# Router work of two images in turn, and expert choice by two maxima, in a Mamba, attention and expert kernel

## The diff under test

The 16 tiles are split by image. In every engine's list the norms, router, slot numbers and scatters of image 0 (which takes only its own `h`) stand ahead of those of image 1; tokens 0 to 1,023 are transposed and their sums begun while the scan's last steps run. Both norms of image 0 come from one set of moments. The two experts are found by a maximum, a mask and a second maximum on the logits, with a key for ties; the two weights and the images' shares are computed by tanh of half a difference, not by exp and a division. Cut to its core (`choose`, `number`, `slot_counts`, and the order of the lists):

```diff
...
-            pool.wait_ge(slots_known, 2)
-            pool.wait_ge(norm_dve, NT)
-            pool.wait_ge(norm_act, NT)
-            for c in range(2):
-                for n in range(NT):
-                    if c and n % 4 == 0:
-                        pool.wait_ge(copied, n // 4 + 1)
-                    pool.indirect_dma_start(
-                        slots[:, :], bass.IndirectOffsetOnAxis(ap=slot_i[:, NT * c + n:NT * c + n + 1], axis=0),
-                        rows[c][:, n, :], None).then_inc(s_scatter, 16)
+            for g in range(NI):
+                pool.wait_ge(slots_known, g + 1)
+                pool.wait_ge(norm_dve, NORM_DVE["xn", g])
+                pool.wait_ge(norm_act, NORM_ACT["xn", g])
+                for c in range(2):
+                    for n in range(HT * g, HT * g + HT):
+                        if c and n % 4 == 0:
+                            pool.wait_ge(copied, n // 4 + 1)
+                        pool.indirect_dma_start(
+                            slots[:, :], bass.IndirectOffsetOnAxis(ap=slot_i[:, NT * c + n:NT * c + n + 1], axis=0),
+                            rows[c][:, n, :], None).then_inc(s_scatter, 16)
...
+            root(0)
+            first_norm(0)
+            root(1)
+            second_norm(0)
             empty_out(UNITS - 1)
-
...
+            empty_turned((1, 3), 0, h_turned, hT, h_out)
+            empty_turned((5, 6), 0, xn_turned, xnT, xn_out)
+            root(2)
+            first_norm(1)
+            act.preload_act_table_set("exp_and_others")
+            empty_turned((1, 3), 1, h_turned, hT, h_out)
+            tanh((4, 0), 0)
+            tanh((2, 5), 1)
+            copy_rows(0)
+            act.wait_ge(share_wanted, 1)
+            act.activation(share_th, share, ACT.Tanh, scale=0.5).then_inc(share_taken, 1)
+            act.wait_ge(shares_known, 2)
+            for n in range(HT // 2, HT):
+                act.activation(t_tok[:, HT + n, :], t_tok[:, HT + n, :], ACT.Identity, bias=u_shift[:, n:n + 1],
+                               scale=u_scale[:, n:n + 1]).then_inc(t_scaled, 1)
+            root(3)
+            second_norm(1)
+            empty_turned((2, 5), 1, xn_turned, xnT, xn_out)
+            copy_rows(1)
...
+            act.preload_act_table_set("gelu_and_others")
+            for g in range(NI):
+                act.activation(v[g]["th"], v[g]["gap"], ACT.Tanh, scale=0.5).then_inc(weighed, 1)
...
+            def choose(g, raw):
+
+                w, s = pick[g], v[g]
+                lg, eq, full = w["logit"].rearrange(by_ne, e=NE), w["same"].rearrange(by_ne, e=NE), [P, HT, NE]
+                dve.wait_ge(logits_made, g + 1)
+                dve.wait_ge(s_moe, 16 * 2)
+                link_all(0)
+                link(dve.tensor_tensor(lg, raw.rearrange("p (n e) -> p n e", e=NE), s["sq"].unsqueeze(2).to_broadcast(full), ALU.mult))
+                link(dve.tensor_tensor(lg, lg, br_sb[:, :].unsqueeze(1).to_broadcast(full), ALU.add))
+                for c in range(2):
+                    largest, chose = s["best"][:, HT * c:HT * c + HT], w["picked"][:, EN * c:EN * c + EN]
+                    link(dve.tensor_reduce(largest, lg, AX.X, ALU.max))
+                    link(dve.tensor_tensor(eq, lg, largest.unsqueeze(2).to_broadcast(full), ALU.is_equal))
+                    dve.wait_ge(sort_const, 9)
+                    link(dve.tensor_tensor(w["same"], w["same"], key, ALU.mult))
+                    link(dve.tensor_reduce(s["top"], eq, AX.X, ALU.max))
+                    link(dve.tensor_tensor(chose.rearrange(by_ne, e=NE), eq, s["top"].unsqueeze(2).to_broadcast(full), ALU.is_equal))
+                    if c == 0:
+                        link(dve.scalar_tensor_tensor(w["logit"], chose, -BEST, w["logit"], ALU.mult, ALU.add))
+                link(dve.tensor_tensor(w["chosen"], w["picked"][:, 0:EN], w["picked"][:, EN:2 * EN], ALU.add))
+                dve.tensor_reduce(w["of_expert"], w["chosen"].rearrange(by_en, e=NE), AX.X, ALU.add).then_inc(chosen_known, 1)
...
+            def number(g, before_it):
+
+                w = pick[g]
+                dve.wait_ge(counted, g + 1)
+                link(dve.tensor_tensor(w["slot_of"], before_it, base_e, ALU.add))
+                by_choice = "p (c k) -> p c k"
+                link(dve.tensor_tensor(w["of_choice"].rearrange(by_choice, c=2), w["picked"].rearrange(by_choice, c=2),
+                                       w["slot_of"].unsqueeze(1).to_broadcast([P, 2, EN]), ALU.mult))
+                link(dve.tensor_reduce(w["slot_f"].rearrange("p (c n) -> p c n", c=2),
+                                       w["of_choice"].rearrange("p (c e n) -> p c n e", c=2, e=NE), AX.X, ALU.add))
+                dve.tensor_copy(slot_i[:, :].rearrange("p (c n) -> p c n", c=2)[:, :, HT * g:HT * g + HT],
+                                w["slot_f"].rearrange("p (c n) -> p c n", c=2)).then_inc(slots_known, 1)
...
+            add_x(0, bank[7])
+            add_x(1, bank[6])
+            dve.wait_ge(t_made, 2)
+            sums(0, range(HT))
+            moments(0)
+            want_first(0)
+            take_first(0)
+            gate(UNITS - 1, 1)
+            dve.wait_ge(norm_known, 1)
+            link(dve.tensor_scalar(v[0]["grow"], v[0]["r"], 1.0, None, ALU.add))
+            link(dve.tensor_tensor(v[0]["var"], v[0]["grow"], v[0]["grow"], ALU.mult))
+            link(dve.tensor_tensor(v[0]["var"], v[0]["var"], v[0]["mv"][:, :, 1], ALU.mult))
+            want_second(0, v[0]["var"])
+            first_norm(0)
+            take_second(0, v[0]["grow"])
+            second_norm(0)
+            add_x(2, bank[0])
+            dve.wait_ge(t_made, 3)
+            sums(1, range(HT // 2))
+            add_x(3, bank[2])
             dve.wait_ge(t_made, 4)
...
-            full = [P, NT, NE, NE]
-            p_f = prob.unsqueeze(2).to_broadcast(full)
-            p_e = prob.unsqueeze(3).to_broadcast(full)
-            link(dve.tensor_tensor(cmp_a, p_f, p_e, ALU.is_gt))
-            link(dve.tensor_tensor(cmp_b, p_f, p_e, ALU.is_equal))
-            link(dve.tensor_tensor(cmp_b.rearrange("p n e f -> p n (e f)"), cmp_b.rearrange("p n e f -> p n (e f)"),
-                                   lower[:, :, :].rearrange("p e f -> p (e f)").unsqueeze(1).to_broadcast([P, NT, NE * NE]), ALU.mult))
-            link(dve.tensor_tensor(cmp_a, cmp_a, cmp_b, ALU.add))
-            link(dve.tensor_reduce(rt[:, 5, :], cmp_a.rearrange("p n e f -> p (n e) f"), AX.X, ALU.add))
...
+            sums(1, range(HT // 2, HT))
+            moments(1)
+            want_first(1)
+            take_first(1)
+            first_norm(1)
+
+            choose(0, bank[7][:, 0:EN])
+            dve.wait_ge(scored, 1)
+            dve.tensor_copy(score0, bank[6][:, 0:HT]).then_inc(score_read, 1)
+            gap(0)
+            number(0, bank[7][:, 0:EN])
+
+            dve.wait_ge(scored, 2)
+            dve.wait_ge(score_read, 1)
+            dve.tensor_tensor(share, bank[1][:, 0:HT], score0, ALU.subtract).then_inc(share_wanted, 1)
+            dve.wait_ge(share_taken, 1)
+            link(dve.tensor_scalar(share, share_th, 0.5, 0.5, ALU.mult, ALU.add))
+            dve.wait_ge(norm_known, 2)
+            link(dve.tensor_tensor(u_scale, share, v[1]["r"], ALU.mult))
+            dve.tensor_tensor(u_shift, share, v[1]["nm"], ALU.mult).then_inc(shares_known, 1)
+            dve.tensor_scalar(u_scale, u_scale, 1.0, None, ALU.add).then_inc(shares_known, 1)
+            dve.tensor_scalar(share0, share_th, -0.5, 0.5, ALU.mult, ALU.add).then_inc(dve_step, 1)
+            dve.wait_ge(norm_act, NORM_ACT["h", 1])
+            dve.wait_ge(norm_dve, NORM_DVE["h", 1])
+            for n in range(HT // 2):
+                dve.scalar_tensor_tensor(t_tok[:, HT + n, :], h_tok[:, HT + n, :], share[:, n:n + 1],
+                                         t_tok[:, HT + n, :], ALU.mult, ALU.add).then_inc(dve_step, 1)
+            link_all(1 + HT // 2)
+            for n in range(HT):
+                if n >= HT // 2:
+                    dve.wait_ge(t_scaled, n - HT // 2 + 1)
+                dve.scalar_tensor_tensor(t_tok[:, HT + n, :], h_tok[:, n, :], share0[:, n:n + 1],
+                                         t_tok[:, HT + n, :], ALU.mult, ALU.add).then_inc(dve_step, 1)
+            link_all(HT)
+            sums(1, range(HT))
+            moments(1)
+            want_second(1, v[1]["mv"][:, :, 1])
+            take_second(1, None)
+            second_norm(1)
+            choose(1, bank[3][:, 0:EN])
+            gap(1)
+            number(1, bank[0][:, 0:EN])
...
+                    if (n, j) == (15, 3):
+                        pe.wait_ge(emptied, FILL["out", 13, 0])
+                        turn_t(0, 7)
+                    if (n, j) == (15, 6):
+                        pe.wait_ge(bu_dve, dve_made(STEPS - 1))
+                        turn_t(1, 6)
             for step in range(STEPS - LAG, STEPS):
                 sum_states(step)
```

(278 more changed lines are left out.)

43 lines of the change are left out of this document (9 added, 34 removed).

## What the kernel has to compute

```python
t = x + conv_mamba(group_norm(x))            # (2, 1024, 128)
h = (t - mean) / sqrt(var + 1e-5)            # layer norm of each token
e = tanh(h @ fc_w.T + fc_b) @ score_w        # one score for each token
t = t + causal_softmax_mix(h, e)             # over the images: image 0 takes h of image 0,
                                             # image 1 a mix of h of both, by softmax of the two e
xn = layer_norm(t)
probs = softmax(t @ Wr + br)                 # 8 experts
top_p, top_idx = top_k(probs, 2)
weights = top_p / top_p.sum()
t = t + sum over the two: weights * expert(xn)   # expert: gelu(xn @ W1 + b1) @ W2 + b2
```

## The kernel as it stood

| | |
|---|---|
| time, median of 3 runs | 1096.36 us (1096.33 to 1096.55) |
| profiled execution | 1096.03 us, span 1094.0 us |
| busy: VectorE, GpSimd, TensorE, ScalarE | 84%, 80%, 79%, 55% of the span |
| 838 to 882 us (last steps of the scan) | VectorE busy 38.86, GpSimd 37.97, TensorE 33.08 |
| 882 to 943 us (norms, scores, router) | VectorE busy 36.26, TensorE 27.88, ScalarE 21.95, GpSimd 0.00 |
| 943 to 987 us (rows to the slots) | GpSimd busy 31.17, VectorE 5.56, TensorE 0.00 |
| 987 to 1094 us (experts, final sum) | TensorE busy 82.80, VectorE 65.54 |

### Profiler output for the unedited kernel

The page is one execution under the profiler, slowest core; times in us unless marked ns, Lnnn a source line. Parts: engine busy times, 40 slices in busy tenths (PEclk is TensorE's granted clock), DMA queues, the critical chain, the costliest instruction groups (busy, mean ns, idle before and its releaser), DMA issues.

```text
span 1094.0 us, 8789 instructions
## 1 busy us (share of the span) xinstructions
PE 863.2 (79%) x2435; PEld 404.6 (37%) x2435; DVE 922.0 (84%) x846; ACT 596.7 (55%) x970; POOL 872.1 (80%) x323
## 2 busy tenths in 40 slices
PE   5748988998898798889988988898897765007992
PEld 4213333433343243333333433333333334007992
DVE  6179999999999999999999999999999954605774
ACT  1455757674766667566756574766654333103551
POOL 3069999999999999999999999999999900372441
PEclk9779999999999999999998999999898886557997
DMA  3334346565565655565653535353653400011224
GB/s 86 149 163 192 132 186 189 194 182 205 158 228 166 216 201 166 192 168 195 185 192 146 202 118 215 113 212 155 234 191 117 135 1 1 22 53 52 64 65 129
DMA packets 58051, 163.31 MB, mean 149 GB/s; under 512 B 6548, under 2 KB 36644, under 8 KB 41620
## 3 DMA queue, kind: packets, MB, share of 16 engines
q1 hardware_dynamic: 55076, 158.03, 42.2%
q0 software_dynamic: 2272, 4.67, 1.3%
q10 hardware_dynamic: 656, 0.07, 0.0%
HBM read 147.00 MB, written 15.75 MB: 149 GB/s over the span
## 4 chain that ended last, share of the span: by engine, by line
DVE 33%; POOL 23%; PE 18%; issue 17%; ACT 5%; DMA 2%; DVEq 1%; SPq 0%; POOLq 0%; ACTq 0%
DVE ring L767 21%; POOL ring L437 11%; DVE ring L752 7%; PE y_ps L1097 6%; PE work L1047 3%; POOL dt L414 3%; POOL slot_rows L482 3%; POOL u L417 3%; POOL ring L428 3%; PE da_ps L1192 2%; PE y_ps L1200 2%; ACT da_ps L595 1%; ACT L542 1%; PE da_ps L995 1%; ACT L546 1%
## 5 line engine op out<-in xcount | busy, mean ns | idle before, releaser
L437 POOL TENSOR_TENSOR ring<-ring,c_rep 128x2048 f32<-128x2048 f32 x127 | 572.4, 4528 | 28.4 <-DVE ring L767 28.3
L767 DVE TENSOR_TENSOR_SCAN ring<-da_ps,ring 128x1024 f32<-128x1024 f32 x256 | 570.5, 2269 | 5.3 <-ACT da_ps L595 5.3
L1097 PE MATMUL y_ps<-ring,ident 128*128 128x512 f32 x1024 | 486.6, 622 | 72.1 <-POOL ring L437 72.0
L595 ACT ACTIVATE da_ps<-dt,decay 128x512 f32<-128x512 f32 x512 | 330.0, 681 | 166.4 <-DVE ring L767 165.8
L1097 PEld LDWEIGHTS y_ps<-ring,ident 128*128 128x128 f32 x1024 | 197.1, 198 | 352.4 <-issue 231.8
L752 DVE TENSOR_TENSOR ring<-u_ps,b_rep 128x2048 f32<-128x2048 f32 x96 | 217.6, 2267 | 28.3 <-ACT u_ps L572 14.8
L428 POOL TENSOR_TENSOR ring<-u,b_rep 128x2048 f32<-128x2048 f32 x32 | 145.2, 4538 | 0.0
L1047 PE MATMUL work<-xpad,w_conv 128*128 128x512 f32 x256 | 127.1, 642 | 22.3 <-ACT xi L532 20.9
L677 ACT ACTIVATE ring<-da_ps,ring 128x128 f32<-128x128 f32 x156 | 44.5, 368 | 77.9 <-PE da_ps L1192 74.6
L1047 PEld LDWEIGHTS work<-xpad,w_conv 128*128 128x128 f32 x256 | 50.8, 204 | 94.9 <-issue 63.2
L488 POOL DMA_INDIRECT y_rows<-ring,idx_i x39 | 37.7, 967 | 54.5 <-DVE ring L968 54.0
(11 more groups left out here) (190 smaller groups left out, 660.3 us busy)
## 6 DMA issues: line engine op xcount, KB each, us to landing
b_rep<-bc_rows SPq DMA_DIRECT2D x64, 1024.0 KB, 4.7
c_rep<-bc_rows SPq DMA_DIRECT2D x64, 1024.0 KB, 4.8
slot_rows<-pad_row SPq DMA_DIRECT2D x8, 1096.5 KB, 11.6
ring<-slot_rows SPq DMA_DIRECT2D x39, 64.5 KB, 1.8
xpad<-in_L_ffn_W_dram SPq DMA_DIRECT2D x1, 2048.0 KB, 11.4
c_rep<-y_rows SPq DMA_DIRECT2D x8, 256.0 KB, 4.8
bc_rows<-xdbl SPq DMA_DIRECT2D x16, 64.0 KB, 1.9
out_dram<-b_rep SPq DMA_DIRECT2D x4, 256.0 KB, 2.5
```

The source lines that it names most:

```text
L437: pool.tensor_tensor(ring[:, step % RING, :], ring[:, step % RING, :], c_rep[:, g, :], ALU.mult).then_inc(cmul_done, 1)
L595: act.activation(da_ps[:, CH * (2 * p + i):CH * (2 * p + i) + CH], dt[:, n % 2, d, :], ACT.Exp, scale=decay[:, place(n)[0], d, s:s + 1]).t ...
L767: dve.tensor_tensor_scan(h, a, h, 0.0, ALU.mult, ALU.add).then_inc(scan_done, 1)
L1097: ins = pe.matmul(y_ps[d][:, :], ident[:, :], ring[:, step % RING, CH * i:CH * i + CH], start=False, stop=(SG * g + i == S - 1))
```

## On the chip

New time over old: 0.9691, so faster.

The changed kernel takes 1062.13 us (median of 4 runs, 1060.9 to 1062.43) against 1096.34 us before; the ratio is 0.9691, 95% interval 0.9664 to 0.9717, a gain of 34.2 us. Its profiled execution took 1060.9 us with a span of 1059.2.

What follows compares the result with a forecast made beforehand. One serial chain through gate, router and GpSimd's 32 scatters was taken to bound the kernel. Image 1's slots near 931 plus 1 + 20 gave 952 against 983.87 plus the issue's end, about 32 us less: 1064 us, range 1058 to 1074.

Steps and rivals of the forecast that it cites:

- 16 of the 32 scatters run under image 1's router: Slots to experts: image 0's 16 scatters, about 20 us, run under image 1's norm and router.
- Image 0's scatters: GpSimd: image 0's slots known near 906 us, its scatters end near 926 to 928.
- The bound that GpSimd alone sets: GpSimd's scatters: GpSimd alone would allow 906 + 1 + 40 = 947 us, capping the gain near 37 us.
- the 16 scatters behind those slots: After image 1's slots: scatters end at 931 + 1 + 20 = 952 us, at 1.24 us per scatter.
- Moments in the wait before the last gate: VectorE before the gate: its 5.01 us wait has room for image 0's first moments.
- The cheaper choice: Choice of experts: four compares of 1.24 us go, some 15 operations of at most 0.30 us come, on half the tokens.
- image 1's router products: Before image 1's logits: its products take half of the 4.71 us of router products.
- image 1's second norm and its logits: Image 1's router: second norm near 917 us, logits near 921.
- image 1's share: Front of image 1's chain: it gets its share near 907 us.
- a forecast 931: End of image 1's router: choice near 925 us, slots near 931.
- The strongest way to a slower time: Routers and scatters: images' lists block each other, scatters beside busy VectorE take twice as long; 1129 us, slower chance 0.03.
- The experts and the final sum: After the last scatter: the expert tiles and the final sum keep their length.

## Review

### Why the prediction was right, and which term was off

The change splits norm, router, slot numbers and scatters by image, and finds the two experts by two maxima. The forecast was 1064 us, 1058 to 1074; measured are 1062.13 us, 34.2 us less than before.

**The main cause: 16 of the 32 scatters run under image 1's router.** The forecast said that only GpSimd's issuing stood between the slot numbers and the experts, and that half of it would be covered. With both images' scatters held back until all slots were known, and nothing else changed, the kernel took 1080.86 us on a chip where the changed kernel takes 1060.07 and the kernel before 1095.65: that is 20.8 of the 35.6 us gained there. Image 0's scatters were forecast to end between 926 and 928 us; the last is issued at 923.85. The bound that GpSimd alone sets did not bind: it waits 5.43 us for image 1's slots. For the 16 scatters behind those slots the forecast took 1 + 20 us; they need 20.4 from the written slots to the end of the last issue. (Its 1.24 us for one scatter divides the 39.67 us from the first start to the last by 32; there are 31 steps, 1.28 us each.)

**Moments in the wait before the last gate.** The forecast said that VectorE's wait of 5.01 us there would hold image 0's first moments. It does: 0.58 us are left, and the gate starts 0.35 us later. The worth of the place was not priced. With the moments put behind the gate the kernel took 1069.06 us, 9.0 us more. Its profiled execution is 9.3 us longer: 3.1 us for the moved operations, 1.4 + 3.8 us because the transposes behind the gate and the products behind those take longer at mean granted clocks of 0.70 and 0.65 (the changed kernel has 1.00 and 0.87 there), and 1.3 us behind the last scatter's start, less 0.3 us by which its gate came earlier.

**The cheaper choice.** Two maxima and tanh put alone into the kernel before took 1091.45 us against 1095.65, 4.2 us less (ratio 0.9961, interval 0.9942 to 0.9981). In the changed kernel the stage from logits to slots is only 2.87 us shorter, on half the tokens: VectorE's choice for image 1 takes 4.4 us (919.47 to 923.83), but 22 matmuls for the counts behind it take 4.9 (923.88 to 928.76), where six took 1.5 before.

**The term that was mis-sized is image 1's router products.** The forecast took half of the 4.71 us that both images' products cost, 2.4 us. They took 3.58, while the same 16 matmuls of image 0 took 1.95. Ahead of image 1's transposes and products TensorE stands still for 9.47 us; here are three stretches of the changed kernel (busy time of TensorE, weight loads, VectorE, ScalarE and GpSimd, each with its number of instructions; then the granted clock, 1.00 for 2.4 GHz and 0.50 for 1.2, and two columns on DMA):

```profile
891.00:904.00 13.00, 12.44 (x78) 9.97 (x78) 6.71 (x28) 7.94 (x16) 0.00 (x0) 0.87 0.01 1
904.00:913.00 9.00, 0.00 (x0) 0.00 (x0) 8.18 (x43) 4.38 (x10) 6.87 (x7) 0.50 0.14 45
913.00:929.00 16.00, 10.39 (x46) 9.83 (x46) 4.24 (x18) 7.50 (x17) 9.06 (x10) 0.50 0.13 42
```

No product runs from 904 to 913 us, and all of image 1's run at 0.50, the 1.2 GHz level; the 14 matmuls for the counts by tile take 3.10 us there and took 1.68 for image 0. The kernel before has such a pause too, ahead of both images' products:

```profile
909.00:920.00 11.00, 0.00 (x0) 0.00 (x0) 9.64 (x49) 2.25 (x5) 0.00 (x0) 0.50 0.00 0
920.00:930.00 10.00, 8.30 (x48) 7.84 (x48) 1.97 (x8) 6.19 (x13) 0.00 (x0) 0.67 0.01 2
```

There 16 transposes of 3.60 us stand between the pause and the products, and the granted clock was 1.00 from 924.9 to 927 us and 0.60 from there to 929.8. So the 4.71 us that were halved are a price at both levels. In the kernel before with the cheaper choice alone, the same 32 matmuls took 7.01 us, at 0.50. The Trainium skill, "TensorE: Matmul & The Clock Gate", Part 1, says that the throttled clock is the default and that activity releases it. The fall to 0.50 in the pause agrees; a release is not seen for image 1, where TensorE was busy for 10.39 of 16 us and stayed at 0.50.

**That the time came within 2 us is in part luck.** The transposes, copies and products between image 1's second norm and its logits were forecast at 4 us (917 to 921) and took 6.4 (913.09 to 919.47). The front made up for it: image 1's share was forecast near 907 us and is read at 903.79, so the slots came at 930 against a forecast 931.

**What was held against it.** The strongest way to a slower time was that the images' lists block each other and that each scatter beside a busy VectorE takes twice as long. Neither came. The first seven scatters take 0.95 to 1.19 us while VectorE is busy for 8.18 of 9 us; in the kernel before, with VectorE idle from 952 to 984 us, one takes 0.95 or 0.96. From the gate to the slots the changed kernel needs 48.16 us with the scatters beside it and 48.11 with all scatters held back. The Trainium skill, "SBUF — State Buffer", section "SBUF: two separate sides", says that GpSimd can't write the descriptors of its DMAs while VectorE holds the port pair that they share. In this trace that could be worth at most the 0.5 us by which those seven together exceed 0.96 each.

The experts and the final sum kept their length, as forecast: 107.52 us against 107.73.

Together the three parts that were undone or done alone give 20.8 + 9.0 + 4.2 = 34.0 us, close to the 35.6 gained on that chip. They were measured on different kernels, so the sum is a check and no proof; what pipelining the two images' norms brings by itself was not run.

### What to carry to other kernels

Where one engine issues a long series of DMAs behind a chain that leaves it idle, split the chain by data so that the first half's issuing runs under the second half's work; the gain is that half of the issuing, as long as it ends before the second half is ready. Look for a wait at the seam, and put the first operations of the next stage into it: their place can be worth more than their length, here 9.0 us for operations that filled 4.4 us of the wait. When a stage is split, do not halve the time of its small products: read at which granted clock they ran, and what TensorE will have done just ahead of each half.

### What the runs showed of the hardware

With image 0's moments behind the gate, two waits of 1.3 us each on TensorE, which end at 887.8 and 889.7 us, were followed by a fall of the granted clock: it was 1.00 from 881 to 887.7 us, 0.70 from 890 to 894.5 and then 0.65 over 16.5 us, with TensorE busy for 16.22 of them. In the changed kernel, without these waits, the same 78 matmuls had a mean of 0.87 and were busy for 12.44 us. That so little waiting goes with 1.4 + 3.8 us of longer transposes and products was not expected. The rows show the two together; a run that only keeps TensorE busy in the waits was not made, so the waits as the cause of the fall are not shown.
